# Folding a bias into a weight tile, a shorter front of Sinkhorn, and a new order of small steps in attention 2

**Profile.** One profiled execution on the slowest core, in us unless ns is written; L12 is line 12 of the kernel. 1 busy time (PEld: TensorE's weight loads), 2 busy tenths in 40 slices (PEclk: granted clock), 3 DMA queues, 4 the chain that ended last, 5 costly groups with the idle time before them and its releaser, 6 DMA issues.

```text
span 618.5 us, 13060 instructions
## 1 busy us (share of the span) xinstructions
PE 530.9 (86%) x3993; PEld 364.3 (59%) x3993; DVE 424.7 (69%) x1166; ACT 317.2 (51%) x751; POOL 130.1 (21%) x163
## 2 busy tenths in 40 slices
PE   6798777878999999999999299999998369999980
PEld 5677534454666666666666257777775246666650
DVE  3788556651776788788788268999982547754454
ACT  1465455455887554564554035666565038863220
POOL 5110000007500000000366312111110066003440
PEclk9966556577999999999999558999998569999995
DMA  8753426346744344344454882232311326411116
GB/s 227 210 187 136 154 78 181 109 137 187 182 154 141 116 140 162 110 139 161 144 188 147 150 175 75 66 75 76 110 33 31 118 80 200 157 52 44 61 63 192
DMA packets 33965, 79.59 MB, mean 129 GB/s; under 512 B 4856, under 2 KB 21696, under 8 KB 33904
## 3 DMA queue, kind: packets, MB, share of 16 engines
q1 hardware_dynamic: 29872, 67.77, 36.5%
q0 software_dynamic: 4032, 11.02, 6.1%
HBM read 62.53 MB, written 16.24 MB: 127 GB/s over the span
## 4 chain that ended last, share of the span: by engine, by line
PE 70%; DVE 14%; issue 4%; DMA 4%; ACT 4%; POOL 1%; SPq 1%; POOLq 0%; DVEq 0%; ACTq 0%
PE bank L805 26%; PE bank L828 12%; PE bank L816 4%; PE bank L954 3%; DVE region L1583 3%; PE bank L928 3%; PE bank L939 2%; DMA region<-normal_rows,gi 2%; PE bank L777 2%; PE bank L699 2%; PE bank L908 2%; PE bank L880 1%; PE bank L888 1%; DMA whi<-token_results 1%; PE bank L623 1%
## 5 line engine op out<-in xcount | busy, mean ns | idle before, releaser
L805 PE MATMUL bank<-whi,region 128*128 x504 | 172.1, 384 | 0.0
L1266 DVE SCALAR_TENSOR_TENSOR wlo<-stage,whi 128x768 f16<-128x768 f32 x96 | 91.4, 959 | 16.7 <-ACT whi L1002 16.7
L1129 ACT ACTIVATE sg<-bank 128x256 f32<-128x256 f32 x126 | 48.4, 384 | 103.4 <-PE bank L805 102.9
L805 PE MATMUL bank<-wlo,region 128*128 x252 | 96.8, 384 | 0.0
L1479 DVE SCALAR_TENSOR_TENSOR hh<-bank,sg 128x256 f32<-128x256 f32 x126 | 53.3, 423 | 58.9 <-ACT sg L1129 52.1
L553 POOL DMA_INDIRECT token_results<-region,si x42 | 48.3, 1150 | 208.6 <-DVE region L1493 207.3
L1002 ACT ACTIVATE whi<-stage 128x768 f16<-128x768 f32 x96 | 80.5, 847 | 0.0
L805 PEld LDWEIGHTS bank<-whi,region 128*128 128x128 f16 x504 | 49.8, 99 | 47.9 <-issue 2.4
L828 PE MATMUL bank<-whi,hThi 128*128 x252 | 68.8, 273 | 1.2 <-DVE hTlo L1485 1.0
L1583 DVE TENSOR_REDUCE region<-bank 112x1 f32<-112x375 f32 x128 | 64.4, 537 | 6.3 <-PE bank L928 5.8
L828 PE MATMUL bank<-wlo,hThi 128*128 x252 | 68.7, 273 | 0.0
(11 more groups left out here) (240 smaller groups left out, 855.9 us busy)
## 6 DMA issues: line engine op xcount, KB each, us to landing
stage<-in_wst SPq DMA_DIRECT2D x48, 768.0 KB, 4.1
whi<-token_results SPq DMA_DIRECT2D x16, 224.0 KB, 5.5
keys<-region SPq DMA_DIRECT2D x16, 187.5 KB
values<-region SPq DMA_DIRECT2D x8, 375.0 KB
wlo<-keys SPq DMA_DIRECT2D x16, 187.5 KB, 3.8
whi<-values SPq DMA_DIRECT2D x8, 375.0 KB
normal_rows<-xn SPq DMA_DIRECT2D x2, 896.0 KB, 6.5
normal_rows<-xn SPq DMA_DIRECT2D x8, 224.0 KB, 3.3
```

What stands on the lines that cost most here:

```text
L805: last = pe.matmul(pb[par][:, :], st[:, s, k, :], mvg[:, w, ds(off + k * 2 * FC, 2 * FC)], start=(n == 0), stop=(n == 3 * KD - 1))
L1129: nc.scalar.activation(sg[:, par, :], pb[par][:, 0:FC], ACT.Silu, scale=1.0 / WSCALE).then_inc(S("silu_ready"), 1)
L1266: nc.vector.scalar_tensor_tensor(wlo[:, w, at], stage[:, v, half * (EW // 2):(half + 1) * (EW // 2)], WSCALE, whi[:, w, at], ALU.mult, ALU ...
```

**Timings so far.**

- Median of 3 runs: 619.92 us (617.84 to 620.47)
- Profiled execution: 620.57 us, span 618.5 us
- TensorE busy: 530.9 us, 86% of the span
- VectorE busy: 424.7 us, 69%
- ScalarE busy: 317.2 us, 51%
- GpSimd busy: 130.1 us, 21%
- Mean granted clock of TensorE: 0.862
- Share of the chain that ended last: TensorE 70%, VectorE 14%, ScalarE 4%, DMA 4%

**Reference program.**

```python
x = x + attn0(layernorm(x), ctx)     # one head of 256; q = xWq+bq, k = ctx Wk+bk, v = ctx Wv+bv, no scaling
x = x + ffn0(layernorm(x))           # router: 20 Sinkhorn turns over 896 tokens x 8 experts, top 2
x = x + attn1(layernorm(x), ctx)     # 16 heads of 16, output product Wo and bias bo
x = x + ffn1(layernorm(x))           # router: softmax, top 2 of 8

def sinkhorn(cost):                  # in ffn0, cost = -logits
    la = cost / 0.05
    for _ in range(20):
        la = la - logsumexp(la, axis=-1, keepdims=True)
        la = la - logsumexp(la, axis=-2, keepdims=True)
    return exp(la)
```

**Modification.** Keys' bias `bk0` loses its tile and its load, and becomes column 129 of each half of the turned key weights, so that the fold's own products yield the bias terms. The product of attention 2's value bias with Wo, which stood between attention 1 and the router, is issued in attention 1's round `t == B`, and its sum into `bo1` after Sinkhorn's first subtraction. The first column scaling of Sinkhorn, once a logarithm, a subtraction and an exponential, becomes the reciprocal of the column sum, used by the next turn in place of ones. The third piece runs after the column maximum instead of before it. In attention 2 the units of the first two batches are spread over more heads, and after the last batch the units have a table of their own.

```diff
-BEFORE = {-1: (("xnT1", 0), ("q", 0), ("place0", 0), ("place1", 0)), 7: (("xnT1", 1), ("shift0", 0), ("q", 1)),
-          11: (("place0", 1), ("place1", 1))}
+BEFORE = {-1: (("xnT1", 0), ("q", 0), ("place0", 0)), 1: (("xnT1", 1),), 5: (("place1", 0),), 7: (("q", 1),),
+          11: (("shift0", 0),), 13: (("place0", 1), ("place1", 1))}
+
+LAST_UNITS = {2: (("avT", -1),), 4: (("xnT2", -2),), 6: (("cat", -1),), 8: (("logits", -2),), 10: (("wo", -1),)}
...
-    for name, step in UNITS.get(h, ()):
+    for name, step in (LAST_UNITS if b == B else UNITS).get(h, ()):
...
-        wk0T = carve(128, KD, C)
+        wk0T = carve(128, KD, C + 1)
...
-            for dst, src in ((wq0T, "wq0T"), (wk0T, "wk0T"), (bq0, "bq0"), (bk0, "bk0")):
+            for dst, src in ((wq0T, "wq0T"), (wk0T, "wk0T"), (bq0, "bq0")):
...
-                    pe.matmul(f[:, k * C:(k + 1) * C], wq0T[:, e, k * 128:(k + 1) * 128], wk0T[:, e, :],
+                    pe.matmul(f[:, k * (C + 1):(k + 1) * (C + 1)], wq0T[:, e, k * 128:(k + 1) * 128], wk0T[:, e, :],
                               start=(e == 0), stop=(e == KD - 1))
...
-            for k in range(KD):
-                for e in range(KD):
-                    pe.matmul(f[:, 2 * C + 1 + k:2 * C + 2 + k], wq0T[:, e, k * 128:(k + 1) * 128],
-                              bk0[:, e:e + 1], start=(e == 0), stop=(e == 1))
...
+                if t == B:
+
+                    pe.wait_ge(S("attn1_in"), 16 * 9)
+                    pe.wait_ge(S("la_ready"), B - NB + 1)
+                    for m in range(KD):
+                        last = pe.matmul(pb[0][0:T, 0:D], bv1[:, m:m + 1].to_broadcast([128, T]), wo1[:, m, :],
+                                         start=(m == 0), stop=(m == KD - 1))
+                    last.then_inc(S("bv_ps"), 1)
...
-                    for n in range(AHEAD):
+                    for n in range(AHEAD - 1):
                         piece(n)
                     pe.wait_ge(S("cmax_part"), 1)
...
                               ).then_inc(S("cmax_all"), 1)
+                    piece(AHEAD - 1)
...
-            pe.wait_ge(S("attn1_in"), 16 * 9)
-            pe.wait_ge(S("la_ready"), B)
-            for m in range(KD):
-                last = pe.matmul(pb[3][0:T, 0:D], bv1[:, m:m + 1].to_broadcast([128, T]), wo1[:, m, :],
-                                 start=(m == 0), stop=(m == KD - 1))
-            last.then_inc(S("bv_ps"), 1)
             routing(0)
...
-                act.wait_ge(n, 4)
-                nc.scalar.activation(cc[:], pb[0][0:T, 0:E], ACT.Ln).then_inc(S("act_out"), 1)
-                act.wait_ge(n, 5)
-                nc.scalar.activation(pv, lv, ACT.Exp).then_inc(S("act_out"), 1)
                 for k in range(AHEAD):
                     piece(k)
...
                     nc.vector.tensor_tensor(la[:], la[:], over_e(rr), ALU.subtract).then_inc(a_in, 1)
+                    dve.wait_ge(S("bv_ps"), 1)
+                    ch(nc.vector.tensor_tensor(bo1[:], pb[0][0:T, 0:D], bo1[:], ALU.add))
                     dve.wait_ge(a_out, 1)
...
                     dve.wait_ge(S("colsum"), 1)
-
-                    nc.vector.tensor_copy(cl[:], pb[0][0:T, 0:E]).then_inc(a_in, 1)
-                    dve.wait_ge(a_out, 4)
-                    nc.vector.tensor_tensor(la[:], la[:], over_b(cc[:]), ALU.subtract).then_inc(a_in, 1)
-                    dve.wait_ge(a_out, 5)
-
-
+                    ch(nc.vector.reciprocal(cc[:], pb[0][0:T, 0:E]))
...
-                    ch(nc.vector.memset(cc[:], 1.0))
                     sink_turn(2, pi, cc, rr)
...
-            dve.wait_ge(S("bv_ps"), 1)
-            ch(nc.vector.tensor_tensor(bo1[:], pb[3][0:T, 0:D], bo1[:], ALU.add))
             routing(0)
```

More of the change, by code:

```diff
@@ L145, in build @@
         bq0 = sb("bq0", [128, KD])
-        bk0 = sb("bk0", [128, KD])
         bv0 = sb("bv0", [T, D])
@@ L573, in _ @@
         def _(pe):
-            pe.wait_ge(S("fold_in"), 16 * 4)
+            pe.wait_ge(S("fold_in"), 16 * 3)
             f = pb[7]
@@ L578, in _ @@
                 for e in range(KD):
-                    pe.matmul(f[:, k * C:(k + 1) * C], wq0T[:, e, k * 128:(k + 1) * 128], wk0T[:, e, :],
+                    pe.matmul(f[:, k * (C + 1):(k + 1) * (C + 1)], wq0T[:, e, k * 128:(k + 1) * 128], wk0T[:, e, :],
                               start=(e == 0), stop=(e == KD - 1))
             for e in range(KD):
-                pe.matmul(f[:, 2 * C:2 * C + 1], wk0T[:, e, :], bq0[:, e:e + 1], start=(e == 0), stop=(e == 1))
-            for k in range(KD):
-                for e in range(KD):
-                    pe.matmul(f[:, 2 * C + 1 + k:2 * C + 2 + k], wq0T[:, e, k * 128:(k + 1) * 128],
-                              bk0[:, e:e + 1], start=(e == 0), stop=(e == 1))
+                pe.matmul(f[:, 2 * C + 2:2 * C + 3], wk0T[:, e, 0:C], bq0[:, e:e + 1], start=(e == 0), stop=(e == 1))
             for e in range(KD):
                 last = pe.matmul(f[:, 2 * C + 3:2 * C + 4], bq0[:, e:e + 1].to_broadcast([128, 128]),
-                                 bk0[:, e:e + 1], start=(e == 0), stop=(e == 1))
+                                 wk0T[:, e, C:C + 1], start=(e == 0), stop=(e == 1))
             last.then_inc(S("fold_ps"), 1)
@@ L609, in folded @@
                 for k in range(KD):
-                    pe.matmul(pb[4 + u][:, 0:T], fold[:, k * C:(k + 1) * C], xnT[:, u, k, :],
+                    pe.matmul(pb[4 + u][:, 0:T], fold[:, k * (C + 1):k * (C + 1) + C], xnT[:, u, k, :],
                               start=(k == 0), stop=(k == 1))
@@ L613, in folded @@
                     last = pe.matmul(pb[u][0:T, 400:401], xnT[:, u, k, :],
-                                     fold[:, 2 * C + 1 + k:2 * C + 2 + k], start=(k == 0), stop=(k == 1))
+                                     fold[:, k * (C + 1) + C:(k + 1) * (C + 1)], start=(k == 0), stop=(k == 1))
                 last.then_inc(S("a_ps"), 1)
@@ L680, in _ @@
                     route(t - 2)
+                if t == B:
[5 more added lines that the diff above has]
+                    last.then_inc(S("bv_ps"), 1)
+            pe.wait_ge(S("la_ready"), B)
             pe.wait_ge(S("const"), 7)
@@ L1014, in _ @@
                     nc.scalar.activation(aT[:, u, :], pb[4 + u][:, 0:T], ACT.Identity,
-                                         bias=fold[:, 2 * C:2 * C + 1]).then_inc(S("a_sb"), 1)
+                                         bias=fold[:, 2 * C + 2:2 * C + 3]).then_inc(S("a_sb"), 1)
                 if 0 <= t - 1 < B:
@@ L1039, in routing @@
                 if lay == 1:
-                    act.wait_ge(n, 5 + 2 * 3 + 1)
+                    act.wait_ge(n, 3 + 2 * 3 + 1)
                     nc.scalar.activation(pv, lv, ACT.Exp).then_inc(S("act_out"), 1)
@@ L1096, in routing @@
                     done = upto
-                    act.wait_ge(n, i * 2 + 6)
+                    act.wait_ge(n, i * 2 + 4)
                     nc.scalar.activation(log_r[:], taken_r[:], ACT.Ln).then_inc(S("act_out"), 1)
                     nc.scalar.activation(log_c[:], taken_c[:], ACT.Ln).then_inc(S("act_out"), 1)
-                    act.wait_ge(n, i * 2 + 7)
+                    act.wait_ge(n, i * 2 + 5)
                     to = pi2 if i % 2 == 0 and i + 1 < SINK_SEGS else pi
@@ L1357, in take_in @@
                     def take_in(j):
-                        dve.wait_ge(a_out, j * 3 + 7)
+                        dve.wait_ge(a_out, j * 3 + 5)
                         ch(nc.vector.tensor_tensor(la[:], la[:], over_e(log_r), ALU.add))
@@ L1380, in routing @@
                                 nc.vector.reciprocal(taken_c[:], pb[0][0:T, 0:E]).then_inc(a_in, 1)
-                                dve.wait_ge(a_in, j * 2 + 6)
+                                dve.wait_ge(a_in, j * 2 + 4)
                             else:
@@ L1385, in routing @@
                                 ch(nc.vector.tensor_tensor(cc[:], cc[:], back_c[:], ALU.mult))
-                                dve.wait_ge(a_out, (j - 1) * 3 + 8)
+                                dve.wait_ge(a_out, (j - 1) * 3 + 6)
                                 scaled = pi2 if scaled is pi else pi
                     take_in(SINK_SEGS - 1)
-                    dve.wait_ge(a_out, SINK_SEGS * 3 + 5)
+                    dve.wait_ge(a_out, SINK_SEGS * 3 + 3)
                 if lay == 0:
@@ L1453, in routing @@
                     nc.vector.tensor_tensor(cl[:], wtop[:, 1, 1, :], wtop[:, 1, 0, :], ALU.subtract).then_inc(a_in, 1)
-                    dve.wait_ge(a_out, 5 + 9 + 2)
+                    dve.wait_ge(a_out, 3 + 9 + 2)
                     ch(nc.vector.tensor_reduce(rr[:], pi[:], AX.X, ALU.add))
@@ L1644 @@
         "wq0T": chunks(f["L0_xattn_Wq"].T, KD),
-        "wk0T": chunks(f["L0_xattn_Wk"].T, KD),
+        "wk0T": np.concatenate([chunks(f["L0_xattn_Wk"].T, KD), f["L0_xattn_bk"].reshape(KD, 128).T[:, :, None]],
+                               axis=2),
         "wv0": f["L0_xattn_Wv"],
         "bq0": f["L0_xattn_bq"].reshape(KD, 128).T,
```

(1 more changed line is left out.)

**After the run.** Faster: a run takes 1.3% less time than it did.

The changed kernel took 612.52 us (median of four runs, 609.05 to 612.76) against 619.12 us for the kernel before (617.84 to 620.47): a ratio of 0.9874, with an interval of 0.9841 to 0.9907. (The quotient of the two medians alone is 0.9893.) The profiled execution took 612.41 us, with a span of 610.5 us instead of 618.5, so the profiled pair lies 8.0 us apart and the medians 6.6 us.

What follows compares the result with a forecast made beforehand. The kernel was taken as one chain, mostly TensorE, with cuts reaching the end where the chain leaves TensorE or runs at a low clock. Gains of 1.9 + 4.4 + 1.6 + 1.1 = 9.0 us gave 611 us, range 606.5 to 615.5.

Steps and rivals of the forecast that it cites:

- the front of the first router: Between attention 1 and the first gather: bias product, addition, logarithm and exponential leave the chain; 4.4 us gained in all.
- attention 1's rounds: Rounds of attention 1: latency chains, so the shift from the start should pass through; 0 us forecast of their own.
- The value bias product leaves the chain: Router: product of 2.03 us moves to TensorE's idle 2.57 us, 0.44 us addition to VectorE's wait; 2.6 us gained.
- A reciprocal for a logarithm, a subtraction and an exponential: Sinkhorn's first column scaling: logarithm, exponential and their 1.28 us table loads go, all but a 0.22 us reciprocal; about 2.6 us.
- the third piece: Keys and values, moved to just ahead of the first column sum, which was expected to wait 0.8 us for it.
- The start: Kernel start: eight bias products of 1.71 us leave the chain, and a load goes; 1.9 us gained.
- The start of attention 2: One placement fewer before the scores, 0.3 us alone; next query's work spread between the maxima; 1.6 us taken.
- The end of attention 2: Last average no longer waits behind older logits of 0.74 us and the turn before them; about 1.1 us gained.
- The feared way to a slower kernel: TensorE's clock rises later at attention 2 or experts, gather queues behind keys' stores: 624 us; slower given 0.02.

**Why the prediction was right, and where it was not.**

The forecast was 611 us; 612.52 us was measured. **The main cause of the gain is the front of the first router**, from the last logit to Sinkhorn's third column sum: from the last logit to the first gather of rows the trace takes 4.16 us less. With that part alone put back (the value bias product, the logarithm and exponential of the first column scaling, the third piece of attention 2's keys and values) the kernel took 616.44 us, 0.9942 of the time before (0.9922 to 0.9962) instead of 0.9874. That is about half of the gain. The rest is the start and the end of attention 2, with about a microsecond each, and gains that can't be put down to the change.

The span lost 8.0 us where 9.0 were forecast, and the medians lie 6.6 us apart. Part of the 8.0 us is probably TensorE's clock: the profiled run of the kernel before had a mean granted clock of 0.862, that of the changed kernel 0.875. In thirteen later runs of the kernel before the span was 616.4 to 617.0 us at 0.878 to 0.882 and 618.6 to 619.5 us at 0.862 to 0.866 (618.2 to 619.9 us in the four between), from which one to two of the 8.0 us are the clock's, as an estimate. That the total came so near is in part luck: 1.5 us that were forecast at the start of attention 2 and 0.5 us at the start of the kernel did not come, and 1.9 us that nobody had forecast came in attention 1's rounds and between the gather and the end of experts 1.

- *The value bias product leaves the chain, forecast 2.6 us: right.* From the last logit to Sinkhorn's first row maximum the trace took 2.89 us and now takes 0.20 us. The product of 2.03 us runs in an earlier round where TensorE waited 2.57 us for VectorE's normalized x, and 0.88 us of that wait is still left. Its addition runs while ScalarE computes the exponential, at no cost to the path: the transposition of the column maxima starts 3.0 us after Sinkhorn's first row maximum in either kernel.
- *A reciprocal for a logarithm, a subtraction and an exponential, forecast 2.6 us, less 0.8 us for the third piece: right in kind, 1.3 us net instead of 1.8.* By TensorE's timeline it takes 4.2 us from the first column sum's start to the third's in the changed kernel and 6.4 us with the router's front put back, so 2.2 us. The first sum starts 1.0 us later, 6.3 us after the first row maximum instead of 5.3; 0.7 us of that it waits behind the third piece of 2.00 us. The piece delays one thing or the other: with it put back ahead of the column maximum, the transposition of the maxima came 1.4 us later, and the third sum 0.4 us later. Two table loads of 1.28 us went with the logarithm and the exponential, but the first of them had been running beside VectorE's sum and the first column sum, so the forecast priced it too high. The Trainium skill, in "ScalarE: Activation LUTs", section "What ACT_TABLE_LOAD costs", gives 1,283 ns for the load and about 1,380 ns more for a drain. The traces agree with the load (1.28 us); the function that follows starts 0.01 to 0.02 us later, so no drain is seen behind it, and the measured 1.28 us is what counts here.
- *The start, forecast 1.9 us: about half of it.* The step that failed is that the load which goes would add to the 1.7 us of products. The eight bias products left the chain, but the fold began later: at 5.5 to 6.1 us in six traces with the new start, at 5.1 and 5.2 us in two with the old one. What was left is 0.7 to 1.4 us (first round's products at 10.1 to 10.7 us instead of 11.4 and 11.5). The fold waits for its last input, and that was now the 1 KB load of the query's bias, landing 3.2 to 3.8 us after its issue instead of 2.4 to 2.5 us; why it lands later stays open. With the start alone put back the kernel took 612.24 us in one run, so the total doesn't show this part.
- *The start of attention 2, forecast 1.6 us: wrong, 0.1 us in the profiled pair.* The step that failed is that spreading the next query's work between the maxima would hide it, which needs a TensorE that is idle between the scores. From the first score to the first value products TensorE was busy 14.83 of 16.21 us before, with a granted clock of 0.50, the lower of its two levels (1.2 GHz). With the same products in the stretch, no order could take more than 1.38 us there at that clock. With the old order put back the stretch from the first turn of x to the first value products took 22.64 us, and 22.55 us with the new one. In another trace with the new order at the same clock, where the first score did not wait for the load of constant ones, it took 22.21 us, and 22.04 us with the exponential's table load moved ahead as well. So the order earned about 0.4 us, by one trace of each, and in the profiled run 0.37 us went into the wait for the ones. The clock is worth more here than the order: two more traces with the new order took 21.91 and 22.01 us at a mean clock of 0.58, and one whose clock rose to a mean of 0.74 from the first score on took 20.53 us. The Trainium skill, in "TensorE: Matmul & The Clock Gate", section "What's actually happening", knows the same two levels of 1.2 and 2.4 GHz; the trace's 0.50 is the first.
- *The end of attention 2, forecast 1.1 us: right, 1.04 us* from the last value products to the last logit (12.52 to 11.48 us). Six traces with the new order after the last batch took 11.27 to 11.48 us; a seventh, in which the last `wo` ran in 1.10 us instead of 1.99, took 10.11 us. No run put this order alone back.
- *Not forecast:* 0.95 us in attention 1's rounds and 0.93 us from the first gather to the end of experts 1 were gained, 0.39 and 0.2 us lost behind the second router. The first of these can't be put down to the change: from the first round's products to the last logit six traces of variants took 59.0 to 61.4 us, the kernel before 60.4 us and the changed one 59.4 us. From 40 us to about the last logit TensorE's granted clock was 0.66 before and 0.75 after. Most of the second is the gather and what follows it, 9.8 us from its issue to the first expert product before and 9.0 to 9.6 us in seven traces after, the longest of them with a first expert product of 0.63 us, as before, and five others of 0.39 us. What shortens it wasn't tried.

The feared way to a slower kernel, a later rise of the clock and a longer gather, did not come about: from attention 2's first score to its first value products the granted clock was 0.50 in both profiled runs, and the first expert product came 9.0 us after the gather's issue instead of 9.8.

**What to carry to other kernels.**

Work that only stands between two stages is worth its full length when moved to where its engine waits for another anyway: read the idle time in front of the next instruction there, and check that it covers the duration. Before counting on hiding work between another engine's operations, compare the engine's busy time with the length of that stretch, at the clock granted there: as long as the same work stays in the stretch, their difference is all that an order can give. When a wait is shortened, look for the inputs that used to land just in time, as a load of constants did here in one of five traces. Before dividing the gain of a profiled pair among the parts of a change, compare the granted clocks of the two: here one to two of 8.0 us were estimated to be the clock's.

**What was not expected.**

With the last of the four loads that the fold needs taken away (and the key weights a column wider), the load before it landed later: 3.2 to 3.8 us after its issue in six traces, against 2.4 and 2.5 us in the two with all four. TensorE's mean clock over the span ranged from 0.862 to 0.892 in eight traces of nearly equal kernels. The stretch at the start of attention 2 moved by 1.5 us with the clock granted in it (20.53 us at a mean of 0.74 from the first score on, 22.04 us at 0.50, in two kernels that differ only in where the constants are loaded), nearly the 1.6 us that the reorder was forecast to give.
